# Two element-wise steps of the attention stage moved from GpSimd to VectorE, with a reordered copy on ScalarE

**Profiler page.** One profiled execution on the slowest core, in us unless ns is written; L12 is line 12 of the kernel. 1 busy time (PEld: TensorE's weight loads), 2 busy tenths in 40 slices (PEclk: granted clock), 3 DMA queues, 4 the chain that ended last, 5 costly groups with the idle time before them and its releaser, 6 DMA issues. The chain is left out here.

```text
span 1044.1 us, 15071 instructions
## 1 busy us (share of the span) xinstructions
PE 964.7 (92%) x4578; PEld 768.0 (74%) x4578; DVE 679.1 (65%) x1162; ACT 508.4 (49%) x1025; POOL 584.8 (56%) x635
## 2 busy tenths in 40 slices
PE   6899989899998989988898999999999899999883
PEld 4688878787787878867777777777777677777662
DVE  5977675867767686786544666555665566635775
ACT  4432433334243343444344666655665556643676
POOL 5333467677766776767773454545545355431655
PEclk9999989899898989998999999999999999999987
DMA  5353233425224241528334999999999999969775
GB/s 167 102 171 111 87 110 117 120 64 163 73 95 114 87 139 54 184 74 282 114 105 129 268 313 320 286 326 312 309 303 287 323 288 301 310 135 313 264 281 208
DMA packets 116671, 203.94 MB, mean 195 GB/s; under 512 B 19440, under 2 KB 59376, under 8 KB 115568
## 3 DMA queue, kind: packets, MB, share of 16 engines
q1 hardware_dynamic: 95104, 159.87, 46.7%
q0 software_dynamic: 20480, 35.77, 15.2%
q10 hardware_dynamic: 1008, 7.34, 2.0%
HBM read 143.03 MB, written 59.90 MB: 194 GB/s over the span
## 5 line engine op out<-in xcount | busy, mean ns | idle before, releaser
L1353 POOL DMA_INDIRECT slot_table<-tokens,slot_of x192 | 207.0, 1078 | 78.6 <-issue 53.5
L1404 POOL DMA_INDIRECT acc_rows<-eo,table_sb x64 | 112.9, 1764 | 184.5 <-ACT eo L833 155.4
L1453 PE MATMUL bank<-x_hi,wqkv_hi 128*128 128x512 f32 x384 | 154.9, 403 | 11.0 <-DVE wqkv_lo L919 11.0
L1453 PE MATMUL bank<-x_lo,wqkv_hi 128*128 128x512 f32 x384 | 151.5, 394 | 0.0
L1453 PE MATMUL bank<-x_hi,wqkv_lo 128*128 128x512 f32 x384 | 151.4, 394 | 0.0
L1231 DVE TENSOR_TENSOR wgu_lo<-wgu,wgu_hi 128x1536 fp32r<-128x1536 f32 x64 | 112.5, 1758 | 45.1 <-ACT wgu_hi L827 45.1
L1453 PE MATMUL bank<-wdn,hid_et 96*128 96x512 f32 x256 | 121.8, 598 | 0.8 <-ACT hid_et L870 0.8
L827 ACT CAST wgu_hi<-wgu 128x1536 fp32r<-128x1536 f32 x64 | 94.4, 1476 | 2.3 <-DMA table_sb<-slot_table 2.3
L1373 POOL TENSOR_TENSOR num<-phi_q,run_kv 128x512 f32<-128x512 f32 x32 | 55.5, 1736 | 70.9 <-DVE phi_q L1141 70.9
L1453 PEld LDWEIGHTS bank<-x_hi,wqkv_hi 128*128 128x128 f32 x384 | 73.6, 192 | 27.1 <-DVE wqkv_lo L919 12.7
L1453 PE MATMUL bank<-wgu_hi,xgt_hi 128*128 128x384 f32 x256 | 91.3, 357 | 0.0
(11 more groups left out here) (156 smaller groups left out, 2273.5 us busy)
## 6 DMA issues: line engine op xcount, KB each, us to landing
wgu<-w_gu SPq DMA_DIRECT2D x64, 768.0 KB, 8.2
wdn<-w_down SPq DMA_DIRECT2D x64, 384.0 KB, 7.9
xres<-x SPq DMA_DIRECT2D x32, 256.0 KB, 3.6
acc_rows<-zeros SPq DMA_DIRECT2D x8, 1024.0 KB, 7.0
x_turned<-x1t SPq DMA_DIRECT2D x32, 256.0 KB
x_rows<-x SPq DMA_DIRECT2D x32, 256.0 KB, 3.4
acc_rows<-x SPq DMA_DIRECT2D x32, 256.0 KB, 3.3
fin<-acc_rows SPq DMA_DIRECT2D x8, 1024.0 KB, 8.6
```

Of the source, the lines that this page charges most:

```text
L1353: pool.indirect_dma_start(table_dram, bass.IndirectOffsetOnAxis(slot_of[:, i, k:k + 1], 0), tokens[:, i:i + 1], None, bounds_check=SLOTS - ...
L1404: pool.indirect_dma_start(acc_dram[e % 2], bass.IndirectOffsetOnAxis(table_sb[:, e:e + 1], 0), eo[eo_slot[e]][:, :], None, bounds_check=T ...
L1453: mm = pe.matmul(out_ap, a, b, start=first and i == 0, stop=final and i == len(products) - 1)
```

**Timings so far.**

- time, median of 3 runs: 1043.1 us (1040.03 to 1043.54)
- profiled execution: 1045.89 us, span 1044.1 us
- PE busy: 964.7 us (92%)
- DVE busy: 679.1 us (65%)
- ACT busy: 508.4 us (49%)
- POOL busy: 584.8 us (56%)

**Task.**

```python
qkv = x @ w_qkv
q, k, v = jnp.split(qkv, 3, axis=-1)            # 16 heads of 32
q, k = elu(q) + 1, elu(k) + 1
decay = sigmoid(decay_param)                    # one per head
running_kv = decay_scan(k * v, decay)           # s_t = decay * s_{t-1} + x_t
running_ksum = decay_scan(k, decay)
den = clip(sum(q * running_ksum), 1e-6)
out = (q * running_kv / den) @ w_out
x1 = layernorm(x + out)
out = layernorm(x1 + moe(x1))                   # gate, top 6 of 64, experts, shared expert
```

**Modification.** VectorE makes the low parts of x and the numerators, both ahead of its wait for `e` and `relu` of k: the numerator of the step before, and the low part of the column of the next block. GpSimd keeps the small steps of the norm and the scatters. ScalarE copies the turned tile ahead of the second `split_att` of a step, not behind it. `out_rows` waits for all four divisions, and then for each `att_lo` ahead of the matmuls that read it, where before it waited for all four of them at the start.

```diff
@@ ScalarE, step
-                split_att()
                 for i in ready:
                     apply_x1(i)
                 if tile is not None:
                     copy_turned(tile)
+                split_att()
                 mix(it, c, 1)
@@ VectorE
+            def x_low(b, k):
+                n = x_load_no(b, k)
+                dve.wait_ge(x_hi_done, n + 1)
+                if b >= 2:
+                    dve.wait_ge(q_mm, KC * (b - 1))
+                dve.tensor_tensor(x_lo[b % 2][:, k, :], x_stage[n % 2][:, :], x_hi[b % 2][:, k, :].bitcast(F32),
+                                  ALU.subtract).then_inc(x_lo_done, 1)
+
+            def numerator(s):
+                dve.wait_ge(phi_q_done, s + 1)
+                dve.wait_ge(run_kv_done, s + 1)
+                if s >= len(num):
+                    dve.wait_ge(att_lo_done, s - len(num) + 1)
+                dve.tensor_tensor(num[s % len(num)][:, :], phi_q[:, :], run_kv[:, :], ALU.mult).then_inc(num_done, 1)
@@ VectorE, step
                 if before_tile is not None:
                     route(before_tile)
+                if s:
+                    numerator(s - 1)
+                if it + 1 < NB:
+                    x_low(it + 1, c)
                 dve.wait_ge(phi_parts, 2 * s + 1)
@@ VectorE, behind the last step
+            numerator(STEPS - 1)
@@ GpSimd, step
-                s = it * KC + c
-                if it + 1 < NB:
-                    b, n = it + 1, x_load_no(it + 1, c)
-                    pool.wait_ge(x_hi_done, n + 1)
-                    if b >= 2:
-                        pool.wait_ge(q_mm, KC * (b - 1))
-                    pool.tensor_tensor(x_lo[b % 2][:, c, :], x_stage[n % 2][:, :], x_hi[b % 2][:, c, :].bitcast(F32),
-                                       ALU.subtract).then_inc(x_lo_done, 1)
                 mix(it, c, 0)
                 mix(it, c, 1)
-                pool.wait_ge(phi_q_done, s + 1)
-                pool.wait_ge(run_kv_done, s + 1)
-                if s >= len(num):
-                    pool.wait_ge(att_lo_done, s - len(num) + 1)
-                pool.tensor_tensor(num[s % len(num)][:, :], phi_q[:, :], run_kv[:, :], ALU.mult).then_inc(num_done, 1)
                 mix(it, c, 2)
@@ TensorE, out_rows
-                pe.wait_ge(att_lo_done, KC * (b + 1))
                 pe.wait_ge(stage_lo, NSTAGE)
                 if i:
                     pe.wait_ge(x1_added, i)
-                products = []
+
+                pe.wait_ge(div_done, KC * (b + 1))
                 for k in range(KC):
-                    products += three(att_hi[:, k, tok], att_lo[:, k, tok], wout_hi[:, k, :], wout_lo[:, k, :])
-                chain(rows_ps[:, :], products).then_inc(out_mm, 1)
+                    pe.wait_ge(att_lo_done, KC * b + k + 1)
+                    mm = chain(rows_ps[:, :], three(att_hi[:, k, tok], att_lo[:, k, tok], wout_hi[:, k, :], wout_lo[:, k, :]),
+                               first=k == 0, final=k == KC - 1)
+                mm.then_inc(out_mm, 1)
```

More of the change, by code:

```diff
@@ L315, in build @@
         fin_in, odd_in, fin_out = sems("fin_in", NFA), sems("odd_in", NFB), sems("fin_out", NFA)
-        consts, x_lo_done, num_done = sem("consts"), sem("x_lo_done"), sem("num_done")
+        consts = sem("consts")
         eps_added, rstd_done, shift_done = sem("eps_added"), sem("rstd_done"), sem("shift_done")
@@ L332, in build @@
         stage_lo, x_lo_first, decay_done = sem("stage_lo"), sem("x_lo_first"), sem("decay_done")
+        x_lo_done, num_done = sem("x_lo_done"), sem("num_done")
         phi_k_done, run_k_done, kv_done, run_kv_done = sem("phi_k_done"), sem("run_k_done"), sem("kv_done"), sem("run_kv_done")
```

**Outcome.** Faster: a run takes 3.6% less time than it did.

| | before | after |
|---|---|---|
| time, median of 10 runs each | 1043.66 us (1040.03 to 1050.23) | 1007.3 us (1002.27 to 1011.94) |
| ratio, 95% interval | | 0.9643 [0.9614, 0.9672] |
| span of the profiled execution | 1044.1 us | 1006.7 us |
| DVE busy / POOL busy | 679.1 / 584.8 us | 677.7 / 487.5 us |

The kernel became 36 us faster, where 25 had been forecast; by the ratio, which compares runs on the same chip, the time is 1006 us (0.9643 of 1043.1 us), just under the lower end of the range, 1007 us. VectorE took on two operations in a step and is busy no longer than before.

A forecast was written before the change was run, and what follows sets the result against it. TensorE was taken as the attention stage's bound: five waits for the turned tile's copy, 16.3 us, cost some 32 us with lost clock; less the added VectorE work, some 25 us net gain gave 1018 us, range 1007 to 1038.

The forecast's parts named there:

- the price of the two operations added to VectorE: VectorE, each step: two operations of some 0.7 us added; of the 32 us some 25 gained net.
- the first block: Attention's first block, where VectorE also splits the weights: may lose 2 to 4 us.
- the bound and the price of a wait: TensorE bounds attention; five x1t waits of about 3.3 us cost some 6.5 us each with lost clock, some 32 us.
- how late VectorE was: VectorE ahead of the top-6 search: att_lo takes 1.80 us beside GpSimd's numerator, 0.68 us elsewhere; 1.1 us comes back.
- the new order on ScalarE: ScalarE: the turned tile's copy no longer stands behind a 1.50 us division idle and the 0.6 us split; 2.1 us.
- the second step of a block: Where VectorE has most other work: the added operations may not fit, and part of TensorE's wait stays.
- The added work fits: VectorE ahead of phi_k: 1.4 us a step fits its 1.8 us wait (44.2 us in 24 times), little to spare.

**Why the prediction was right in its mechanism and short in its size.**

The main cause, stated outright: GpSimd's two operations in each step, the low part of x and the numerator, made VectorE's operations beside them wait. In the kernel before, phi_q took 1244 ns and att_lo 952 ns in the mean; after, 686 and 673 ns. VectorE was late by that ahead of the top-6 search, ScalarE therefore copied the turned tile late, and TensorE waited 3.3 us for it once in a block and then ran at half clock for nearly 7 us. With the operations moved to VectorE both the wait and the half clock are gone. With the move alone the kernel took 1011.35 us, against 1043.45 us for the kernel before on the same chip. With multiplications of the same shape given back to GpSimd, on data that nobody reads, 25 of the 36 us were lost again (1032.29 us); with a fill in their place, about as long but reading nothing, none (1007.18 us).

The step that failed is the price of the two operations added to VectorE. The prediction took 7 of 32 us off for them: part of TensorE's wait was to stay, and the first block was to lose 2 to 4 us. The runs show neither loss: TensorE has 0.2 us of waits left between 60 and 420 us, and its first gate came 3.7 us earlier, because the same move gave VectorE more time back than the added operations take.

**Right: the bound and the price of a wait.** The forecast was five waits, 16.3 us in all, and some 3.5 us of lost clock with each, 32 us together. Measured: from TensorE's first gate to the last scan of v the stage lasted 362.7 us before (98.6 to 461.3) and 328.5 us after (94.9 to 423.4), 34.2 us less. In that stretch of the kernel before stand the five waits and a sixth of 1.3 us, 17.6 us in all, and a granted clock of 0.83 in four stretches of 20 us, 0.85 in a fifth and 0.98 in a sixth, which is 17.0 us: together 34.6 us. Nothing came or went behind it: from the last scan to the end it is 582.8 us before and 583.3 us after.

**Wrong in size: how late VectorE was.** The prediction counted one stall in front of the top-6 search, the 1.1 us of att_lo beside the numerator (1.80 us instead of 0.68 us), and 2.1 us for the new order on ScalarE: 3.2 of 3.3 us. It did not look one instruction further back. phi_q was stalled too, by the low part of x, for another 1.5 us (timeline of the kernel before; start, duration, instruction):

```profile
250.48 2.23 DVE L1141 SCALAR_TENSOR_TENSOR phi_q<-e,relu 128x512 f32<-128x512 f32 x1
...
250.84 1.32 POOL L1365 TENSOR_TENSOR x_lo<-x_stage,x_hi 128x512 fp32r<-128x512 f32 x1
```

The two stalls are 2.7 us, and the runs measured both parts by themselves: with the move alone TensorE's wait went from 3.28 us to 0.53 us, with the new order alone to 1.2 us. Together they are 4.8 us against a wait of 3.3 us; the trace after has 1.4 us of slack at that place, about the difference. So there was room for what the second step of a block might have cost, and no part of the wait stayed.

**Wrong: the first block.** It was to lose 2 to 4 us to the two added operations; it gained 3.7 us (first gate at 98.6 us before, 94.9 us after; at 95.8 to 96.7 us in the three other kernels that have the move and no multiplications on GpSimd). There the splits of the weights and phi_k on VectorE were stalled by GpSimd as well: wqkv_lo went from 999 to 738 ns, phi_k from 1396 to 685 ns, wout_lo from 1229 to 684 ns. By their counts of 12, 5 and 4 that gives 8.9 us back, more than the 6.1 us of the nine operations added by then. With GpSimd reading again beside the added operations the first gate came at 102.6 us, 4 us later than before: the forecast loss, had the stalls stayed.

These terms are the missing 11 to 12 us: some 4 us of waiting that was to stay, 2 us by which the waits cost more than 32 us, and 6 to 7 us of the first block.

**The added work fits, for a reason that was not counted.** The prediction fitted 1.4 us a step into VectorE's 1.8 us of wait ahead of phi_k. That wait fell from 44.2 us in 60 to 440 us to 10.5 us in 60 to 420 us, and the rest was paid by the stalls: VectorE was busy 679.1 us before and 677.7 us after, with 60 instructions more.

**What the small parts are worth.** The order of the copy, the larger term of the prediction's 3.2 us, gave nothing alone (1.001 [0.9986, 1.0033]): its wait went to 1.2 us, but TensorE then stood 1.66 us for the last att_lo just behind it, a wait that the prediction did not look at. The order and the new waits of out_rows without the move gave 8 us (0.9913 [0.9873, 0.9954]). With the move, each of the two adds some 4 us by the medians, hardly clear of the noise, and 3.2 and 1.5 us by the waits in the traces.

**The port.** VectorE's operations of 128x512 with two tiles in SBUF ended about 0.55 us after GpSimd's operation beside them ended, for an operation that takes 0.69 us alone, so they wait for nearly all of it. The Trainium skill, page "SBUF — State Buffer", section "Who interferes with whom", says that VectorE's second input comes through a read interface shared with GpSimd, that this is an exclusive lock, and that a GpSimd instruction that only writes does not contend with such an operation. The runs here agree: phi_q took 1117 ns in the mean beside a multiplication, 685 ns beside a fill.

**What to carry to other kernels.**

An operation moved to an idle engine "for free" may be paid for by its neighbour: compare the mean time of one and the same instruction with its shortest, and where it is far above, look which operation of GpSimd ends just before it does. Follow a late wait back through several instructions of the engine that is late, not only to the first long one. And a wait that is shortened by a new order in the queue is worth little while the next instruction waits for the same late engine.

**What was not expected of the hardware.**

- A recorded start does not tell which of two operations goes first. phi_q is recorded as starting at 250.48 us and GpSimd's x_lo at 250.84 us, and yet phi_q ends at 252.71, 0.55 us after x_lo at 252.16.
- GpSimd pays too: its numerator takes 1.82 us beside VectorE's product qk, against a shortest of 1.28 us.
- GpSimd's indirect DMAs do not hold VectorE up: after the change 126 of them stand between 60 and 400 us, 1.07 us each, and the longest phi_q is 0.75 us.
- Two short waits can cost the clock too. A single wait of 1.3 us in the kernel before left it at 1.00. With 1.16 us and 1.66 us, and 1.1 us of small matmuls between them, the clock of the 20 us fell to 0.91 to 0.93. With 1.2 us and 2.0 us, about 7 us of matmuls apart, it fell to 0.91 in three blocks of five; with 0.60 us and 1.56 us, as far apart, it stayed at 1.00. What decides between them these runs don't settle.
